# Start of a token phase: order and grouping of the weight loads, and the waits on them

**Profile.** One profiled execution on the slowest core, in us unless ns is written; L12 is line 12 of the kernel. 1 busy time (PEld: TensorE's weight loads), 2 busy tenths in 40 slices (PEclk: granted clock), 3 DMA queues, 4 the chain that ended last, 5 costly groups with the idle time before them and its releaser, 6 DMA issues. The chain is left out here.

```text
span 2231.9 us, 49605 instructions
## 1 busy us (share of the span) xinstructions
PE 1841.9 (83%) x15617; PEld 1312.9 (59%) x15617; DVE 1289.3 (58%) x4923; ACT 1052.3 (47%) x2721; POOL 1390.1 (62%) x1946
## 2 busy tenths in 40 slices
PE   0799998898999899989989998999987069999910
PEld 0466574656566565757566666657575058888800
DVE  0454665655656556656556565566553447777767
ACT  0445555454545444554545454445542035555546
POOL 2465565847576756758475767567573336666677
PEclk9868999898989889998989898899997579999955
DMA  7111111111111111111111111111110654445368
GB/s 140 50 32 31 41 50 49 62 43 48 43 57 41 60 42 49 50 46 60 48 48 43 55 43 60 40 51 49 37 47 29 181 203 154 151 152 151 116 214 258
DMA packets 153697, 174.28 MB, mean 78 GB/s; under 512 B 24800, under 2 KB 141280, under 8 KB 153184
## 3 DMA queue, kind: packets, MB, share of 16 engines
q1 hardware_dynamic: 139616, 133.26, 20.5%
q0 software_dynamic: 13824, 37.84, 4.7%
HBM read 80.41 MB, written 57.49 MB: 62 GB/s over the span
## 5 line engine op out<-in xcount | busy, mean ns | idle before, releaser
L1065 DVE CUSTOM_DVE_ANT_0 sbias<-s_ps,near,negmf 128x128 f32<-128x128 f32 x1024 | 288.1, 347 | 172.9 <-PE s_ps L484 166.2
L725 ACT COPY pT<-t_ps 128x512 f32<-128x512 f32 x256 | 148.7, 581 | 401.5 <-PE t_ps L493 393.3
L718 ACT ACTIVATE prob<-sbias,negm 128x128 f32<-128x128 f32 x1024 | 325.6, 393 | 23.6 <-DVE negm L1065 23.1
L424 PE MATMUL lin<-xn2T,w_f 128*128 128x512 f32 x512 | 231.5, 603 | 18.5 <-ACTq L683 18.5
L534 PE MATMUL lin<-w_f,hT 128*128 128x256 f32 x1024 | 246.7, 396 | 0.0
L939 POOL TENSOR_TENSOR x_res<-x_res,b_out 128x256 f32<-128x256 f32 x64 | 44.6, 726 | 311.8 <-DMA x_res<-in_L_attn_x 311.7
L883 POOL TENSOR_TENSOR prod<-qf,kT 128x256 f32<-128x256 f32 x320 | 225.3, 736 | 13.8 <-ACT qm L694 13.8
L507 PEld LDWEIGHTS o_ps<-v,pT 128*64 128x64 f32 x4096 | 153.1, 148 | 128.5 <-ACT pT L725 71.5
L507 PE MATMUL o_ps<-v,pT 128*64 128x17 f32 x4096 | 177.5, 220 | 59.6 <-ACT pT L725 50.2
L534 PEld LDWEIGHTS lin<-w_f,hT 128*128 128x128 f32 x1024 | 196.2, 196 | 27.8
L911 POOL TENSOR_TENSOR facc<-facc,fprod 128x256 f32<-128x256 f32 x256 | 185.9, 726 | 20.1
(11 more groups left out here) (161 smaller groups left out, 3617.4 us busy)
## 6 DMA issues: line engine op xcount, KB each, us to landing
xe<-slot_rows SPq DMA_DIRECT2D x144, 128.5 KB, 2.1
crows<-expert_rows SPq DMA_DIRECT2D x32, 512.0 KB, 5.6
v<-v SPq DMA_DIRECT2D x143, 68.0 KB, 2.0
x_in<-in_L_attn_x SPq DMA_DIRECT2D x64, 128.0 KB, 2.3
x_res<-in_L_attn_x SPq DMA_DIRECT2D x64, 128.0 KB, 2.3
y_rows<-y SPq DMA_DIRECT2D x64, 128.0 KB, 1.8
ew<-in_L_ffn_W SPq DMA_DIRECT2D x8, 1024.0 KB, 17.3
held<-y_rows SPq DMA_DIRECT2D x64, 128.0 KB
```

Of the source, the lines that this page charges most:

```text
L424: mm = pe.matmul(lin_bank(i, name, n)[:, 0:cols], l, r, start=(c == 0), stop=(c == len(lhs) - 1))
L718: ins = act.activation(prob[:, r, k], sbias[:, r, k], ACT.Exp, bias=negm[:, u % 2, h:h + 1], scale=-1.0)
L725: act.copy(pT[:, m % RINGS].rearrange("p k q -> p (k q)"), t_ps[m % 2][:]).then_inc(S["pT_ready"], 1)
L1065: dve.tensor_tensor_reduce(sbias[:, r, k], s_ps[m % 2][:, k * P:k * P + P], bias[:, h], 1.0, negmf[:, u % 2, h:h + 1], ALU.add, ALU.min, n ...
```

**Starting point.**

| | before |
|---|---|
| median of 3 runs | 2236.58 us (2230.14 to 2248.72) |
| the profiled execution | 2233.55 us |
| its span | 2231.9 us |
| its granted TensorE clock, mean | 0.887 |
| TensorE busy | 1841.9 us (83%) |
| VectorE busy | 1289.3 us (58%) |
| ScalarE busy | 1052.3 us (47%) |
| GpSimd busy | 1390.1 us (62%) |

**Computes.**

```python
# x: (8, 1024, 256) float32, 16 heads of 16; one batch row after the other
xn   = ln(x) * g1 + b1
q, k, v = split(xn @ qkv_w + qkv_b)
s    = (q . shift(k, delta)) * hd**-0.5 + pos_bias        # delta in 0..32, 48, 64, 96, 128, 192, 256, 384
flat = sum_delta softmax(s)[delta] * shift(v, delta)
x1   = x + (flat * sigmoid(xn @ gate_w + gate_b)) @ out_w + out_b
a    = x1 + gelu((ln(x1) * g2 + b2) @ fc1_w + fc1_b) @ fc2_w + fc2_b
x    = layernorm(x + a)
# a mixture of 16 experts, two for each token
w, e = top_k(softmax(x @ Wr + br), 2);  w = w / sum(w)
y    = sum_k w[k] * (gelu(layernorm(x @ W1[e_k] + b1[e_k]) * g1[e_k] + be1[e_k]) @ W2[e_k] + b2[e_k])
out  = layernorm(x + y)
```

**Change tried.** The loads are put in the order of their first use and split: nine of them keep the semaphore `w_loaded`, the constants get one of their own (`c_loaded`), ten go to a group `later_loaded` (output projection, feed-forward, router, their biases). The store of the band to HBM is issued between the two halves of the first group, and the reads of `near` ahead of the later group; `near0` is read only in its columns 64 to 127, as the rest is written by the corner mask. TensorE waits for the constants ahead of the input transposes, for `w_loaded` ahead of the projections, and for `later_loaded` in the first pass. VectorE runs the first statistics and the normalisation without a wait on weights, waits for `w_loaded` ahead of the transposed copies, and for `near` at the first scores. GpSimd does the first root ahead of its wait on weights, and the corner mask between the first and the second set of products; scaling `w_out` and subtracting `b_out` from `b_f2` come after the second set.

```diff
--- before.py
+++ after.py
@@ -293,15 +293,15 @@
     def values(t):
         return t.rearrange("p (h d) -> p h d", d=VD)[:, :, 0:HD]
 
-    W_LOADS = 20
+    W_LOADS, LATER_LOADS = 9, 10
 
     @block.sync
     def _(sp):
         for u in range(NT):
             sp.sem_inc(S["y_stored"][u], PRIMED)
 
-        def load(dst, src):
-            sp.dma_start(dst, src, allow_slow_non_contiguous=True).then_inc(S["w_loaded"], 16)
+        def load(dst, src, done="w_loaded"):
+            sp.dma_start(dst, src, allow_slow_non_contiguous=True).then_inc(S[done], 16)
 
         def load_tokens(j, u):
             sp.dma_start(x_in[:, u], x_dram[bass.ds((j * NT + u) % TILES, 1)].rearrange("o p d -> (o p) d")
@@ -326,39 +326,39 @@
         sp.dma_start(pbr[:], a["pos_bias_rev"]).then_inc(S["pb_loaded"], 16)
         for u in range(NT):
             load_tokens(0, u)
-        load(cst[:], a["consts"])
-        load(w_in[:, :, 0:3 * D], a["L0_attn_qkv_w"].rearrange("(c p) n -> p c n", p=P))
-        load(w_in[:, :, 3 * D:4 * D], a["L0_attn_gate_w"].rearrange("(c p) n -> p c n", p=P))
+        sp.dma_start(cst[:], a["consts"]).then_inc(S["c_loaded"], 16)
         load(g1c, a["L0_attn_ln1_g"].rearrange("(c p) -> p c", p=P))
         load(b1c, a["L0_attn_ln1_b"].rearrange("(c p) -> p c", p=P))
-        load(g2c, a["L0_attn_ln2_g"].rearrange("(c p) -> p c", p=P))
-        load(b2c, a["L0_attn_ln2_b"].rearrange("(c p) -> p c", p=P))
+        load(w_in[:, :, 0:3 * D], a["L0_attn_qkv_w"].rearrange("(c p) n -> p c n", p=P))
         load(bqc, a["L0_attn_qkv_b"][0:D].rearrange("(c p) -> p c", p=P))
         load(bkc, a["L0_attn_qkv_b"][D:2 * D].rearrange("(c p) -> p c", p=P))
-        load(f1c, a["L0_attn_fc1_b"].rearrange("(c p) -> p c", p=P))
+        sp.wait_ge(S["band_ready"], 3)
+        sp.dma_start(rep_dram, band[:].unsqueeze(1).to_broadcast([H, HALF, WIN + HALF])).then_inc(S["rep_stored"], 16)
+        load(farb[:], a["pos_bias_rev"][:, 0:NF].rearrange("(o h) j -> o h j", o=1).to_broadcast([P, H, NF]))
+        load(w_in[:, :, 3 * D:4 * D], a["L0_attn_gate_w"].rearrange("(c p) n -> p c n", p=P))
         load(b_vg[:, 0:D], bcast(a["L0_attn_qkv_b"][2 * D:3 * D]))
         load(b_vg[:, D:2 * D], bcast(a["L0_attn_gate_b"]))
-        load(b_out[:], bcast(a["L0_attn_out_b"]))
-        load(b_f2[:], bcast(a["L0_attn_fc2_b"]))
-        load(b_r[:], bcast(a["L0_ffn_br"]))
-        load(farb[:], a["pos_bias_rev"][:, 0:NF].rearrange("(o h) j -> o h j", o=1).to_broadcast([P, H, NF]))
-        load(w_out[:], a["L0_attn_out_w"].rearrange("(c p) n -> p c n", p=P))
-        load(w_f1[:], a["L0_attn_fc1_w"].rearrange("(c p) n -> p c n", p=P))
-        load(w_f2[:], a["L0_attn_fc2_w"].rearrange("(c p) n -> p c n", p=P))
-        load(w_r[:], a["L0_ffn_Wr"].rearrange("(c p) n -> p c n", p=P))
-
-        sp.wait_ge(S["w_loaded"], 16 * W_LOADS)
+        sp.wait_ge(S["c_loaded"], 16)
+        sp.wait_ge(S["rep_stored"], 16)
+        shifted = rep_dram.rearrange("h q x -> h (q x)")[:, HALF - 1:HALF - 1 + HALF * (WIN + HALF - 1)]
+        shifted = shifted.rearrange("h (q x) -> q h x", q=HALF)[:, :, 0:WIN]
+        for b in range(2):
+            sp.dma_start(near[b * HALF:b * HALF + HALF], shifted).then_inc(S["near_loaded"], 16)
+        for b in range(2):
+            sp.dma_start(near0[b * HALF:b * HALF + HALF, :, CORNER:WIN], shifted[:, :, CORNER:WIN]).then_inc(S["near_loaded"], 16)
+        load(b_out[:], bcast(a["L0_attn_out_b"]), "later_loaded")
+        load(w_out[:], a["L0_attn_out_w"].rearrange("(c p) n -> p c n", p=P), "later_loaded")
+        load(b_f2[:], bcast(a["L0_attn_fc2_b"]), "later_loaded")
+        load(g2c, a["L0_attn_ln2_g"].rearrange("(c p) -> p c", p=P), "later_loaded")
+        load(b2c, a["L0_attn_ln2_b"].rearrange("(c p) -> p c", p=P), "later_loaded")
+        load(f1c, a["L0_attn_fc1_b"].rearrange("(c p) -> p c", p=P), "later_loaded")
+        load(w_f1[:], a["L0_attn_fc1_w"].rearrange("(c p) n -> p c n", p=P), "later_loaded")
+        load(w_f2[:], a["L0_attn_fc2_w"].rearrange("(c p) n -> p c n", p=P), "later_loaded")
+        load(w_r[:], a["L0_ffn_Wr"].rearrange("(c p) n -> p c n", p=P), "later_loaded")
+        load(b_r[:], bcast(a["L0_ffn_br"]), "later_loaded")
         sp.dma_start(xs_rows[E * REGION * P:(E * REGION + E) * P, D].rearrange("(i p) -> p i", p=P),
                      cst[:, C_DEST + 2 * TILES + E:C_DEST + 2 * (TILES + E)], allow_slow_non_contiguous=True
                      ).then_inc(S["xs_zeroed"], 16)
-        sp.wait_ge(S["band_ready"], 3)
-        sp.dma_start(rep_dram, band[:].unsqueeze(1).to_broadcast([H, HALF, WIN + HALF])).then_inc(S["rep_stored"], 16)
-        sp.wait_ge(S["rep_stored"], 16)
-        shifted = rep_dram.rearrange("h q x -> h (q x)")[:, HALF - 1:HALF - 1 + HALF * (WIN + HALF - 1)]
-        shifted = shifted.rearrange("h (q x) -> q h x", q=HALF)[:, :, 0:WIN]
-        for t in (near, near0):
-            for b in range(2):
-                sp.dma_start(t[b * HALF:b * HALF + HALF], shifted).then_inc(S["near_loaded"], 16)
         shift_values(0, (0, 1))
 
         def keep_history(i):
@@ -409,7 +409,7 @@
     def _(pe):
         for name in PRIMED_BY["tensor"]:
             pe.sem_inc(S[name], PRIMED)
-        pe.wait_ge(S["w_loaded"], 16 * W_LOADS)
+        pe.wait_ge(S["c_loaded"], 16)
 
         def turn_tile(i, name, u, src):
             lin_wait_free(pe, i, name, u)
@@ -563,6 +563,7 @@
 
         for j in range(2):
             input_turn(PRO, 0, j)
+        pe.wait_ge(S["w_loaded"], 16 * W_LOADS)
         for name in "qk":
             for m in range(KC):
                 channels(PRO, 0, name, m)
@@ -575,7 +576,6 @@
         far_turn(PRO, 0, 0)
 
         pe.wait_ge(S["hist_zero"], 5)
-        pe.wait_ge(S["bq4_ready"], 2)
         scores(0, 0)
 
         def one(i):
@@ -616,6 +616,9 @@
                 weigh(i, 2 * n - 1)
                 if n in (3, 5):
                     far_turn(i, i, n // 2 + 1)
+                if n == 4 and i == 0:
+                    pe.wait_ge(S["later_ready"], 2)
+                    pe.wait_ge(S["later_loaded"], 16 * LATER_LOADS)
                 if n in (4, 6):
                     out_proj(i, n // 2 - 2)
                 if n == 6 and more(i):
@@ -669,8 +672,9 @@
     def _(act):
         for name in PRIMED_BY["scalar"]:
             act.sem_inc(S[name], PRIMED)
+        act.wait_ge(S["c_loaded"], 16)
         act.wait_ge(S["w_loaded"], 16 * W_LOADS)
-        act.wait_ge(S["bq4_ready"], 2)
+        act.wait_ge(S["bq4_ready"], 1)
 
         def second_turned(i, j):
 
@@ -819,6 +823,8 @@
                 second_copy(i - 1, 1)
             if more(i):
                 far_copied(i, 0)
+            if i == 0:
+                act.wait_ge(S["later_loaded"], 16 * LATER_LOADS)
             second_turned(i, 0)
             if more(i):
                 gates(i + 1, (0, 1))
@@ -839,6 +845,14 @@
         for name in PRIMED_BY["gpsimd"]:
             pool.sem_inc(S[name], PRIMED)
 
+        def norm(k, i, u0, u1, stats, done, ready):
+
+            pool.wait_ge(S[stats], i * NT + u1)
+            stand(pool, S["pool_held"])
+            pool.tensor_scalar(ve[k][:, u0:u1], mv[k][:, u0:u1, 1], EPS, None, ALU.add).then_inc(S[done], u1 - u0)
+            pool.wait_ge(S[done], i * NT + u1)
+            pool.tensor_tensor(rstd[k][:, u0:u1], ve[k][:, u0:u1], neghalf[:, u0:u1], ALU.pow).then_inc(S[ready], u1 - u0)
+
         pool.memset(kT[:, :, 0:HIST], 0.0).then_inc(S["hist_zero"], 1)
         pool.memset(v[:], 1.0).then_inc(S["hist_zero"], 1)
         pool.memset(v64[:], 1.0).then_inc(S["hist_zero"], 1)
@@ -846,10 +860,11 @@
         pool.memset(zero[:], 0.0).then_inc(S["zero_ready"], 1)
         pool.memset(ones[:], 1.0).then_inc(S["hist_zero"], 1)
 
+        pool.wait_ge(S["hist_zero"], 5)
+        norm(0, 0, 0, NT, "mv1_ready", "eps1", "rstd1")
+        pool.wait_ge(S["c_loaded"], 16)
         pool.wait_ge(S["w_loaded"], 16 * W_LOADS)
         pool.tensor_scalar(bq4, bqc, SCALE, None, ALU.mult).then_inc(S["bq4_ready"], 1)
-        pool.tensor_scalar(w_out[:], w_out[:], 0.5, None, ALU.mult).then_inc(S["bq4_ready"], 1)
-        pool.tensor_tensor(b_f2[:], b_f2[:], b_out[:], ALU.subtract).then_inc(S["farbs_ready"], 1)
         for g in range(HALVES):
             for u in range(NT):
                 at = C_FM + (g * NT + u) * NF
@@ -857,22 +872,11 @@
                 pool.tensor_tensor(farbs[:, g, u], farb[:], fm, ALU.add).then_inc(S["farbs_ready"], 1)
         pool.tensor_scalar(counts[:], cst[:, C_IOTA:C_IOTA + E], float(REGION * P), None, ALU.mult
                            ).then_inc(S["farbs_ready"], 1)
-        pool.wait_ge(S["farbs_ready"], HALVES * NT + 2)
-        pool.wait_ge(S["hist_zero"], 5)
-
         def corner_mask(g, first=None):
 
             pool.tensor_tensor(near0[:, :, 0:CORNER], near[:, :, 0:CORNER],
                                cst[:, C_START:C_START + HALVES][:, g].unsqueeze(2).to_broadcast([P, H, CORNER]), ALU.add
```

(29 more changed lines are left out.)

**Estimate beforehand.** The prediction took a start-up chain to bound the kernel: VectorE's statistics waiting for near, behind the band's round trip and twenty weight loads. 33 us saved less 4 us costs gave 29 us off 2236.58 us: 2207 us, range 2192 to 2219.

**Effect.** New time over old: 0.986, so faster.

| | before | after |
|---|---|---|
| median | 2235.51 us (4 runs, 2230.14 to 2248.72) | 2207.51 us (4 runs, 2201.43 to 2208.03) |
| ratio, 95% interval | | 0.986 (0.9814 to 0.9906) |
| profiled execution, its span | 2233.55, 2231.9 us | 2207.36, 2205.7 us |
| granted TensorE clock, mean | 0.887 | 0.885 |
| TensorE busy | 1841.9 us | 1844.4 us |

What follows compares the result with a forecast made beforehand.

Steps and rivals of the forecast that it cites:

- The wait for near on VectorE falls away.: Kernel start: VectorE's 47.24 us wait goes, so statistics, root, apply and transposes can run from about 5 to about 12 us.
- The transposed input (xnT) is gated by four loads behind the band's store, near 24 us.: First pass: store ends near 19 us, four loads near 24; xnT starts about 24 instead of 57 us, 33 us saved.
- near's first reader: First pass: near is there by 35 us, ahead of its first reader at 24 + 18.5 = 42.5 us.
- 4 us of costs in the first pass.: First pass: corner mask (1.89 us), scaling and a possible later-load wait, taken as 4 us against the 33 us saved.
- scaling w_out and b_f: GpSimd, first pass: this work (1.50 + 0.72 us) lies ahead of the third product, part of the 4 us.
- a wait for the later loads: First pass: a second wait of a microsecond may come from later loads landing near 44 us.
- Everything behind just shifts: no row there is touched.: After the start: the sixteen passes, routing, experts and combining only shift, with no row touched.
- The rival that the clock falls once the idle start is gone, 2244 us.: TensorE in the passes: clock 2% lower, 1841.9 us of work grows by 37 us, about 2244 us; no own chance given.

**Why the prediction came out.**

The prediction was 2207 us, 29 us less; measured were 2207.5 us, 28.0 us less (ratio 0.986, 0.9814 to 0.9906). The main cause of the measured outcome is the start: the first pass's transposed input starts at 23.42 instead of 57.00 us, and its first exponents come at 47.5 instead of 77.3 us. Point by point:

- **The wait for near on VectorE falls away.** Right. The statistics started at 50.67 us, after a wait of 47.24 us, and start at 3.76 us now. Both the new waits and the new order were needed for the whole gain. With the new waits but the old order of the loads near came only at 50.2 us, as before, and the kernel took 2212.8 us. With the new order but VectorE still waiting for near ahead of its statistics, near had landed at 30.4 us, 20.3 us earlier than before; the transposed input started at 36.9 us, and the kernel took 2215.2 us. Each gives most of the 28.0 us (22.8 and 20.5 us), so the two gains must not be added.
- **The transposed input (xnT) is gated by four loads behind the band's store, near 24 us.** Right in place and size: 23.42 us. With the store behind those loads it started at 15.15 us (the kernel took 2209.8 us), so the queueing was shown. The forecast took near's first reader to be VectorE at 42.5 us. It is the corner mask on GpSimd, at 39.76 us; near was in time for both, as it had landed at 32.1 us when the mask was moved ahead of both sets of products. The Trainium skill, "DMA: Bandwidth & Descriptors", section "Queues, rings and completion order", says that each DMA engine takes descriptors in the order of its ring; the 8.3 us that one 768 KB store in front of four loads cost agrees with it.
- **4 us of costs in the first pass.** The forecast put them down to the corner mask, to scaling w_out and b_f, and to a wait for the later loads. The lead of the changed kernel shrank from 33.6 us at the transposed input to 29.8 us at the first exponents, near the 4 us, but only half of it for a reason given. 1.9 us is the corner mask between the products; with the mask moved ahead of them the first exponents came 2.25 us earlier, and the kernel took 2198.7 us. Scaling w_out and b_f (2.2 us) was not on the path to them. The rest is TensorE's clock. The sixteen projection matmuls took 9.61 instead of 8.56 us: they start at the lower clock level, their weight loads following each other every 0.85 us, and at every 0.43 us after the clock has risen, 5.0 us after their start in the changed kernel (30.8 us) and 2.9 us before (62.2 us). This does not go with the length of the pause ahead of them: they took 8.57 us after a pause of 12.3 us with the old load order, and 9.26 us after one of 1.6 us with VectorE's wait put back. The sums of the second products took 1.92 instead of 1.07 us, at a granted clock that had just fallen (0.53 from 44 to 55 us, where the same work before had 1.00). The rows are, after and before:

```profile
44.00:55.00 11.00, 9.47 (x65) 5.98 (x65) 5.96 (x38) 3.35 (x11) 6.68 (x9) 0.53 0.32 88
76.00:87.00 11.00, 9.97 (x141) 6.65 (x132) 7.40 (x43) 6.71 (x21) 3.10 (x5) 1.00 0.27 69
```

  No wait for the later loads showed: GpSimd scales w_out at 45.04 us, right behind its second products.
- **"Everything behind just shifts: no row there is touched."** This is the step that failed, and its errors cancelled in part. Pass 0 is here the stretch from the first exponents of the first pass to those of the second, and so on. For the same TensorE instructions pass 0 took 98.2 instead of 103.7 us, at a clock of 0.84 against 0.75; passes 1 to 3 took 311.0 instead of 302.3 us, at 0.91 against 0.93. Together with 0.4 us further on that turned a lead of 29.8 us at the first exponents into 26.2 us in the span. That the forecast of 29 us lies within 1 us of the measured 28.0 us is therefore partly luck. The runs show how large this term can be. First exponents 2.25 us earlier (mask moved) came with 8.8 us less in all, 5.4 us earlier (store moved) with 2.3 us more, and 10.5 and 13.1 us later (one half of the change) with only 5.3 and 7.6 us more.
- **The rival that the clock falls once the idle start is gone, 2244 us.** Not seen. TensorE's busy time went from 1841.9 to 1844.4 us. The mean granted clock went from 0.887 to 0.885, but it counts the stretch ahead of TensorE's first clock record as full speed (62.2 us before, 30.8 us after). The time lost by it is the same: 0.113 of 2231.9 us and 0.115 of 2205.7 us are 252 and 254 us.

What is shown: the lead at the start, its two arrivals, the store in the queue, and that the lengths of equal stretches go with TensorE's busy time and granted clock. Over the six kernels profiled (before, after, and the four variants), pass 0 takes 97.6 to 98.2 us at 0.83 or 0.84, 101.1 us at 0.78, and 103.7 and 106.9 us at 0.75, with TensorE idle for 13 to 17 us in each.

What stays open is why the clock falls where it does. One thing goes together in the six. In four TensorE stood idle for 2.4 to 16.1 us ahead of the sums of the second products; the clock fell within that pause, and the sums took 1.92 us. In the kernel before and with the mask moved ahead the pause was 0.6 us, the sums took 1.07 us, and the clock first fell 14 to 15 us later. Moving the mask removed both the pause and the early fall, but pass 0 was hardly shorter for it (97.6 against 98.2 us), and there the first fall came in the midst of dense work. Each kernel was profiled once, and the runs of one kernel scatter over 4 to 19 us, so no single run settles how the last few microseconds divide.

**What to carry to other kernels.**

Read a start-up as a set of arrivals at the first reader and ask which comes last once the first wait is gone; a long HBM round trip is issued as soon as its source exists, but it delays what is queued behind it: here one 768 KB store cost the four loads behind it 8.3 us. Each half of such a change can show more than half of the gain (here 22.8 and 20.5 of 28.0 us), so the halves must not be added. In this kernel, where TensorE is busy some 90% of the time and its granted clock varies, a shift of the start was carried to the end only to within several microseconds, so a gain of a few microseconds at the start is not to be judged from one run.

**What the runs showed of the hardware.**

- The granted clock stood at its lower level (1.2 GHz) for long stretches of dense work on a single core. In the kernel before, from 103 to 147 us:

```profile
103.00:147.00 44.00, 38.47 (x341) 29.63 (x342) 21.59 (x101) 18.14 (x53) 31.02 (x44) 0.50 0.07 24
```

TensorE is busy 38.47 of 44 us there, at 0.50, and its 512-column projection matmuls take 1.06 us at the median, against 0.59 us in the changed kernel, whose clock is 0.96 from 104 to 147 us, in a later part of its work. In both kernels passes 4 to 15 have a mean of 0.91.

- The profile's granted clock reads 1.00 ahead of its first record, also where TensorE's weight loads show the lower level: from 59.25 to 61.97 us before they follow each other every 0.85 us, from 62.50 us on every 0.43 us.

- A store of 768 KB from 16 partitions took 10.6 us from issue to landing by itself and 11.2 us with loads around it. SyncE's issue of the load two places behind it took 9.07 us, against 4.26 us with the store moved behind that load, and 0.47 us in the kernel before. Here what was queued ahead held up the issuing engine as well.
